# A four-layer graph network kernel: a new order of items on all engines, the x low part on VectorE, x blocks requested a group earlier

### What does this kernel compute?

```python
def L0(x, mask, adj):          # 8 heads of 64
    q, k, v = split(x @ W_qkv)
    attn = softmax(q @ k.T * scale, masked) * 0.33
    attn = attn + 0.33 * adj + 0.33 * exp(-adj)     # masked
    return (attn @ v) @ W_out + b_out
def L1(x, adj):                # hypergraph convolution, twice
    H = adj != 0
    conv = lambda x, W, b: Dn * (H @ (Be * (H.T @ (x @ W.T)))) + b
    return conv(layer_norm(relu(conv(x, W1, b1))) * gamma + beta, W2, b2) + x
def L2(x, adj):                # diffusion with 2 steps
    e = leaky_relu(sj[None, :] + si[:, None] + ab, 0.2)
    t = adj * exp(e); t = t / (t.sum(-1) + 1e-12)
    return relu(x @ Wk[0] + bk[0] + (t @ x) @ Wk[1] + bk[1] + (t @ t @ x) @ Wk[2] + bk[2])
def L3(x, adj):
    return relu(concat([x, adj @ x / max(deg, 1e-6)]) @ W3.T)
x = layernorm(x + L0(x, nodemask, adj)); x = layernorm(x + L1(x, adj))
x = layernorm(x + L2(x, adj));           x = layernorm(x + L3(x, adj))
```

### What does the change do?

- The order of the items in a pass changes on all engines. Of the q/k quarters of group s+1, three (0, 1, 2) now run in the pass before, quarter 2 between `T3_(0)` and `T3_(1)`, and only quarter 3 at the head of the pass.
- 16 of the 21 assignments of steady products to PSUM banks change (the diff shows most of them).
- The low part of x (`xT0_lo`) is subtracted on VectorE, behind `z2_`, and no longer on GpSimd. The transpose `xT_` goes from the middle of VectorE's list to its head; `incidence` goes from the head to the end of the pass before.
- SyncE requests the four x blocks of group s+2 in the pass that requests the other inputs of group s+1. At the start the x blocks are requested by ScalarE's queue, and W2 and W1 come earlier on SyncE's.
- Each small product has a semaphore of its own in place of the shared step counters, and the loop variable runs over s (2 to 30), where it ran over the group before.

```diff
-        bank_qk = (4, 0, 3, 0)
+        bank_qk = (3, 5, 1, 5)
-        bank_AT = 4
+        bank_AT = 2
-        bank_PT = (1, 2)
-        bank_PV = (6, 6)
-        bank_y0 = (5, 2)
-        bank_ax = (2, 7)
-        bank_h = (4, 7)
-        bank_hT = (0, 4)
-        bank_y1 = (1, 3)
-        bank_xT2 = 7
+        bank_PT = (1, 3)
+        bank_PV = (6, 4)
+        bank_y0 = (0, 5)
+        bank_ax = (0, 4)
+        bank_h = (6, 0)
+        bank_hT = (1, 4)
+        bank_y1 = (5, 3)
+        bank_xT2 = 5
...
-        bank_T3 = (6, 0)
+        bank_T3 = (4, 5)
...
# VectorE
+            def xT0_(i):
+                low_part(xT0[1][:].rearrange("p c g n -> p (c g n)"), xT[:].rearrange("p c b r -> p (c b r)"),
+                         xT0[0][:].rearrange("p c g n -> p (c g n)"), act_xT0, i + 1, dve_xT0)
...
# GpSimd
-                def xlow_():
-
-                    pool.wait_ge(act_xT0, i + 1)
-                    pool.wait_ge(pe_v, i * G)
-                    pool.tensor_tensor(xT0[1][:].rearrange("p c g n -> p (c g n)"), xT[:].rearrange("p c b r -> p (c b r)"),
-                                       xT0[0][:].rearrange("p c g n -> p (c g n)").bitcast(F32), ALU.subtract)\
-                        .then_inc(pool_xT0, 1)
```

More of the change, by code:

```diff
@@ L263, in gnn_stack_kernel @@
             sem("pool_" + n) for n in ("resid1", "rsh", "rs1", "rs2", "rs3", "aT"))
[L264 to L284, removed]
+        (dve_cnt, dve_Be0, dve_dsafe, dve_drec, dve_rl, dve_bn0, dve_bnh, dve_bn1, dve_gmax, dve_den, dve_rden, dve_bn2,
+         dve_degb, dve_y3, dve_bn3) = (
+            sem("dve_" + n) for n in ("cnt", "Be0", "dsafe", "drec", "rl", "bn0", "bnh", "bn1", "gmax", "den", "rden", "bn2",
+                                      "degb", "y3", "bn3"))
+        pool_gate0 = sem("pool_gate0")
+        pool_sc = [sem("pool_sc%d" % n) for n in range(5)]
         raw = wqkv_raw
@@ L349, in after, with live @@
                 eng.wait_ge(done, group * per + count)
+        def live(group, first):
+            return not isinstance(group, int) or first <= group < ITERS
         def x_block(i, k):
@@ L413, in store_group, with loads @@
                 sp.dma_start(og[:, bass.ds(j * G, G), :], xout[:]).then_inc(y_out, 16)
[L415 to L418, removed]
+            def loads(s):
+                load_ablk(s + 1)
+                load_x(s + 1)
+                load_mask(s + 1)
+                load_adj(s + 1)
+            load_xblk(1)
+            load_xblk(2)
+            loads(0)
+            load_xblk(3)
+            loads(1)
+            with sp.Fori(2, ITERS - 2) as s:
+                store_group(s - 2)
+                load_xblk(s + 2)
+                loads(s)
+            store_group(ITERS - 4)
+            loads(ITERS - 2)
+            store_group(ITERS - 3)
             store_group(ITERS - 2)
@@ new lines, in group @@
+            def group(s):
+                if live(s, 1):
+                    after(pe, dve_o3, 2, s - 2, 2)
+                    qk_(s, 3)
+                if live(s - 1, 0):
+                    h_(s - 1, 0)
+                    h_(s - 1, 1)
+                if live(s, 1):
+                    S_(s, 0)
+                if live(s - 1, 0):
+                    hT_(s - 1, 0)
+                if live(s, 1):
+                    S_(s, 1)
+                if live(s - 1, 0):
+                    hT_(s - 1, 1)
+                    hw_(s - 1, 0)
+                    hw_(s - 1, 1)
+                    y1_(s - 1, 0)
+                if live(s, 1):
+                    v_(s, 0)
+                if live(s - 1, 0):
+                    after(pe, act_exp, 4, s, 2)
+                    y1_(s - 1, 1)
+                if live(s, 1):
+                    v_(s, 1)
+                if live(s - 1, 0):
+                    xT2_(s - 1)
+                if live(s, 1):
+                    PT_(s, 0)
+                if live(s - 1, 0):
+                    Z_(s - 1, 0)
+                    Z_(s - 1, 1)
+                    si_(s - 1, 0)
+                    si_(s - 1, 1)
+                if live(s, 1):
+                    after(pe, act_Z1, 2, s - 1, 1)
+                    PV_(s, 0)
+                if live(s + 1, 2):
+                    after(pe, act_Z2, 2, s - 1, 1)
+                    after(pe, dve_Z2, 2, s - 1, 1)
+                    qk_(s + 1, 0)
+                if live(s - 1, 0):
+                    T1_(s - 1, 0)
+                if live(s + 1, 2):
+                    qk_(s + 1, 1)
+                if live(s - 1, 0):
+                    after(pe, dve_z0, 2, s - 1, 2)
+                    T1_(s - 1, 1)
+                if live(s, 1):
+                    after(pe, act_qk, 4, s + 1, 1)
+                    PT_(s, 1)
+                if live(s - 1, 0):
+                    T2_(s - 1, 0)
+                if live(s, 1):
+                    W_(s, 0)
+                if live(s - 1, 0):
+                    after(pe, dve_o2, 2, s - 1, 1)
+                    T2_(s - 1, 1)
+                    xT3_(s - 1, 0)
+                if live(s, 1):
+                    PV_(s, 1)
+                if live(s - 1, 0):
+                    Z3_(s - 1, 0)
+                    xT3_(s - 1, 1)
+                if live(s, 1):
+                    W_(s, 1)
+                if live(s - 1, 0):
+                    Z3_(s - 1, 1)
+                    T3_(s - 1, 0)
+                if live(s, 1):
+                    AT_(s)
+                if live(s + 1, 1):
+                    qk_(s + 1, 2)
+                if live(s - 1, 0):
+                    T3_(s - 1, 1)
+                if live(s, 1):
+                    ax_(s, 0)
+                    ax_(s, 1)
@@ L807, in _ @@
             first()
+            group(0)
             set_up_done(pe)
[L809 to L813, removed]
+            group(1)
+            with pe.Fori(2, ITERS - 1) as s:
+                group(s)
+            group(ITERS - 1)
+            group(ITERS)
         @block.scalar
@@ new lines, in group @@
+                if live(s, 1):
+                    carry(s)
+                if live(s + 1, 2):
+                    qk_(s + 1, 1)
+                if live(s, 1):
+                    OT_(s, 1)
+                    BHT_(s)
+                if live(s - 1, 0):
+                    x3_(s - 1, 0)
+                    xT3_(s - 1, 1)
+                    Z3_(s - 1, 0)
+                    x3_(s - 1, 1)
+                    Z3_(s - 1, 1)
+                if live(s, 1):
+                    AT_(s)
+                    x1_(s, 0)
+                    x1_(s, 1)
+                    ax_(s, 0)
@@ L1105, in _ @@
             first()
+            group(0)
             set_up_done(act)
-            group(1, 0, 2)
-            with act.Fori(1, ITERS - 2) as j:
-                group(j + 1, j, j + 2)
-            group(ITERS - 1, ITERS - 2, None)
-            group(None, ITERS - 1, None)
+            group(1)
+            with act.Fori(2, ITERS - 1) as s:
+                group(s)
+            group(ITERS - 1)
+            group(ITERS)
         @block.vector
@@ new lines, in norm_, with OT_ @@
+            def norm_(i, t, half):
+                dve.wait_ge(pool_gate, i + 1)
+                dve.wait_ge(dve_rl, i * 2 * G + 2 * t + half + 1)
+                for h in range(half * (HEADS // 2), (half + 1) * (HEADS // 2)):
+                    last = dve.scalar_tensor_tensor(prob[:, t, h, :], prob[:, t, h, :], rl[:, t, h:h + 1], gate[:, t],
+                                                    ALU.mult, ALU.add)
+                last.then_inc(dve_attn, 1)
+            def OT_(i, t):
+                low_part(oT[1][:, t].rearrange("p k n -> p (k n)"), PS[:, bank_PV[t], :],
+                         oT[0][:, t].rearrange("p k n -> p (k n)"), act_OT, i * G + t + 1, dve_OT)
@@ new lines, in group @@
+            def group(s):
+                if live(s - 1, 0):
+                    degb_(s - 1)
+                    hb_(s - 1, 0)
+                if live(s + 1, 2):
+                    xT_(s + 1)
+                if live(s - 1, 0):
+                    hb_(s - 1, 1)
+                    bnh_(s - 1, 0)
+                if live(s, 1):
+                    max_(s, 0)
+                if live(s - 1, 0):
+                    mvh_(s - 1, 0)
+                    bnh_(s - 1, 1)
+                    hT_(s - 1, 0)
+                if live(s, 1):
+                    cnt_(s)
+                if live(s - 1, 0):
+                    hT_(s - 1, 1)
+                if live(s, 1):
+                    Dsum_(s, 0)
+                if live(s - 1, 0):
+                    hw_(s - 1, 0)
+                    mvh_(s - 1, 1)
+                if live(s, 1):
+                    max_(s, 1)
+                    rl_(s, 0, 0)
+                if live(s - 1, 0):
+                    hw_(s - 1, 1)
+                if live(s, 1):
+                    norm_(s, 0, 0)
+                    rl_(s, 0, 1)
+                if live(s - 1, 0):
+                    y1_(s - 1, 0)
+                    bn1_(s - 1, 0)
+                    y1_(s - 1, 1)
```

(133 more changed lines are left out.)

983 lines of the change are left out of this document (340 added, 643 removed).

### What did one profiled run look like?

How to read it: one execution, slowest core, us unless ns; L and a number is a source line. 1 busy time by engine, 2 the same in 40 slices (tenths; PEclk the granted TensorE clock), 3 DMA queues, 4 the chain that set the end, 5 groups by cost and what they waited for, 6 DMA issues and landing times.

```text
span 1319.6 us, 33509 instructions
## 1 busy us (share of the span) xinstructions
PE 1242.3 (94%) x9397; PEld 1092.9 (83%) x9397; DVE 1116.4 (85%) x3431; ACT 959.8 (73%) x2774; POOL 534.5 (41%) x1158
## 2 busy tenths in 40 slices
PE   5799999999999999999999999999999999999995
PEld 4588888888888888888888888888888888888874
DVE  3788888988888898888898888898888888888885
ACT  4477777777777777777777777777777777777773
POOL 3234434334434333444334444434443433344432
PEclk9899999999999999999999999999999999999998
DMA  8001111011111011111011111101111101111000
GB/s 233 19 13 38 37 37 31 14 32 33 37 37 35 12 33 31 37 37 36 21 24 29 37 37 37 28 17 29 37 37 37 33 12 34 32 37 37 16 9 9
DMA packets 146695, 45.14 MB, mean 34 GB/s; under 512 B 110576, under 2 KB 145520, under 8 KB 146672
## 3 DMA queue, kind: packets, MB, share of 16 engines
q1 hardware_dynamic: 145088, 44.07, 14.5%
q0 software_dynamic: 176, 0.52, 0.1%
q10 hardware_dynamic: 1408, 0.27, 0.1%
HBM read 36.45 MB, written 8.39 MB: 34 GB/s over the span
## 4 chain that ended last, share of the span: by engine, by line
PE 83%; DVE 10%; ACT 3%; issue 2%; SPq 1%; DMA 0%; POOL 0%; DVEq 0%; POOLq 0%; ACTq 0%
PE PS L427 14%; PE PS L431 13%; PE PS L428 13%; DVE prob L1287 5%; PE PS L502 5%; PE PS L556 5%; PE PS L506 5%; PE PS L503 5%; PE PS L536 4%; PE PS L546 4%; PE PS L592 3%; PE PS L576 2%; PE PS L606 2%; PE PS L528 2%; ACT zb_hi L983 1%
## 5 line engine op out<-in xcount | busy, mean ns | idle before, releaser
L1724 POOL TENSOR_TENSOR rs<-mv,eps_c 128x1 f32<-128x1 f32 x256 | 59.7, 233 | 555.2 <-DVE mv L1201 555.2
L1728 POOL TENSOR_TENSOR rs<-rs,mhalf 128x1 f32<-128x1 f32 x320 | 176.5, 551 | 25.3
L888 ACT ACTIVATE prob<-PS,neg_max 128x128 f32<-128x128 f32 x512 | 179.6, 416 | 2.0 <-DVE neg_max L1274 2.0
L1287 DVE SCALAR_TENSOR_TENSOR prob<-prob,rl,gate 128x128 f32<-128x128 f32 x512 | 176.5, 406 | 1.5
L502 PE MATMUL PS<-xT_hi,wqk_hi 128*128 128x256 f32 x512 | 141.0, 297 | 0.0
L503 PE MATMUL PS<-xT_hi,wqk_lo 128*128 128x256 f32 x512 | 134.7, 285 | 0.0
L888 ACT ACTIVATION_READ_ACCUMULATOR prob<-PS,neg_max 128x1 f32 x512 | 131.5, 257 | 0.0
L506 PE MATMUL PS<-xT_lo,wqk_hi 128*128 128x256 f32 x512 | 103.8, 285 | 0.0
L1321 DVE SCALAR_TENSOR_TENSOR hid<-PS,Dn,b_bc 128x512 f32<-128x512 f32 x64 | 48.0, 751 | 65.9 <-PE PS L431 65.9
L1734 POOL TENSOR_SCALAR rs<-mv,rs 128x1 f32<-128x1 f32 x256 | 81.2, 317 | 53.0 <-POOL rs L1728 52.6
L502 PEld LDWEIGHTS PS<-xT_hi,wqk_hi 128*128 128x128 f32 x512 | 98.3, 192 | 5.3 <-issue 5.0
(11 more groups left out here) (223 smaller groups left out, 4236.9 us busy)
## 6 DMA issues: line engine op xcount, KB each, us to landing
xblk<-in_x_dram SPq DMA_DIRECT2D x128, 64.0 KB, 2.5
xin<-in_x_dram SPq DMA_DIRECT2D x32, 256.0 KB, 2.8
out_dram<-xout SPq DMA_DIRECT2D x32, 256.0 KB, 2.2
adj_in<-in_adj_dram SPq DMA_DIRECT2D x32, 128.0 KB, 2.1
ablk<-in_adj_dram SPq DMA_DIRECT2D x128, 32.0 KB, 1.9
wrow<-in_adj_dram SPq DMA_DIRECT2D x32, 128.0 KB, 4.5
wqkv_raw<-in_L_gnn_W_qkv_dram SPq DMA_DIRECT2D x1, 1536.0 KB, 7.4
w_raw<-in_L_gnn_W_dram SPq DMA_DIRECT2D x3, 512.0 KB, 5.2
```

The costliest lines, as they stand in the source:

```text
L888: last = act.activation(prob[:, t, h, :], PS[:, bank, k * P:(k + 1) * P], ACT.Exp, bias=neg_max[:, t, h:h + 1], accum_out=row_sum[:, t, h: ...
L1287: last = dve.scalar_tensor_tensor(prob[:, t, h, :], prob[:, t, h, :], rl[:, t, h:h + 1], gate[:, t], ALU.mult, ALU.add)
L1728: return pool.tensor_tensor(rs[:, n, g, 1:2], rs[:, n, g, 0:1], mhalf[:], ALU.pow)
```

### How long did it take before?

| | |
|---|---|
| median of 3 runs | 1321.21 us |
| profiled execution, time / span | 1321.37 / 1319.6 us |
| TensorE (PE) busy | 1242.3 us, 94% |
| VectorE (DVE) busy | 1116.4 us, 85% |
| ScalarE (ACT) busy | 959.8 us, 73% |
| GpSimd (POOL) busy | 534.5 us, 41% |
| chain that ended last | PE 83%, DVE 10%, ACT 3%, issue 2% |
| DMA | mean 34 GB/s |

### What did the forecast say?

TensorE was taken to set the pace, busy 38.85 of each 40 us. The sum was 1321 - 23 - 11.5 + 15 + 3 - 3 = 1301 us, with 1279 to 1321 in 8 of 10 cases.

### Faster or slower?

New time over old: 0.9717, so faster.

| | before | after |
|---|---|---|
| median | 1320.64 us (1319.53 to 1321.63, 4 runs) | 1283.3 us (1282.46 to 1283.97, 4 runs) |
| ratio, 95% interval | | 0.9717 (0.97 to 0.9734) |
| profiled span | 1319.6 us | 1281.4 us |

A forecast was written before the change was run, and what follows sets the result against it.

The forecast's parts named there:

- the moves of the subtraction and of the x transpose: VectorE before `sji`: taking both out of that stretch brings VectorE there over 1 us earlier, ending the 0.77 us wait, -23 us.
- both waits: TensorE's named waits: `sji`, 0.77 us a group, gone for -23 us; `zb_lo`, 0.39 us, covered by the q/k quarter, -11.5 us.
- a perfect order: TensorE in the steady groups: with its amount of work otherwise unchanged, about 34 us is the most that could return.
- The new wait in front of the attention scores: TensorE before `S_(0)`: waits 0.4 to 0.85 us for mask rows, `mbc` and a `qk` eviction; taken as 0.5 us in 30 groups, +15 us.
- the earlier weight requests: At the kernel's start: requesting weights earlier may save 3 us.
- The later alphas: Alphas, now behind the subtraction, come later and may cost 0.1 us a group, +3 us.

### Why was the prediction right, and where its terms were off?

The forecast was 1301 us in a range of 1279 to 1321, faster with a chance of 0.83. The kernel takes 1283.3 us against 1320.64: the side was right, the time lies in the range, and the gain was put at 20 us where it is 37.3.

**The main cause** is that VectorE no longer comes late to `sji`, the small product for which TensorE waits in each group. With only the x low part moved from GpSimd to VectorE, the old kernel takes 1291.96 us against 1319.84, which is three quarters of the gain. What made VectorE late was shown by a run that added to that kernel a GpSimd subtraction of 1.42 us whose result nobody reads: four attention products on VectorE went from 1.14 to 2.18 us and the time back to 1322.29 us. The prediction said this, from the one place in which the two stood beside each other. The rest of the gain comes from the q/k quarter between `T3_(0)` and `T3_(1)`, with which that kernel takes 1287.46 us, and from the other moves, which were not run one by one.

**The new order does the same by another way, which the prediction did not see.** It credited the moves of the subtraction and of the x transpose. Yet with the low part put back on GpSimd and the rest of the change kept, the kernel takes 1284.73 us. There the attention products have all started before GpSimd's subtraction starts, in all passes but one, and keep their length. So moving the subtraction and the new order are substitutes; their gains don't add. The transpose was not needed for `sji`: the wait was gone in the old kernel with the transpose still in its place. Put back to the middle of VectorE's list in the new kernel, it costs 5 us (1288.36 us), by a wait of the weight loads for another product.

**The step that failed is the size of both waits.** The prediction priced them by the idle time that the profile names, 0.77 us a group for `sji` (-23 us in all) and 0.39 us for `zb_lo` (-11.5 us), the low part for which the last product of `T3_(1)` waits. It took their sum, 34 us, for all that a perfect order could return; the 30 passes got 44.3 us shorter. A matmul's busy time overlaps that of its neighbours, and in the overlap lies the rest: before, the two transposes of `sji` start at 674.62 and 675.66 us, 1.04 us apart, and the profile calls 0.77 us of it idle; without the wait both take 0.38 us together, against 0.27 us for one, so that they start 0.11 us apart. Taken from such starts, the steady pass is accounted for (us a group, before and after):

| stretch | before | after | difference |
|---|---|---|---|
| first `sji` transpose to the product with v | 1.29 | 0.31 | -0.98 |
| first product of `T3_(1)` to the first `ax` product | 1.11 | 0.36 | -0.75 |
| the eight `ax` products | 0.94 | 0.82 | -0.12 |
| first scores, q/k products | 0.99 | 1.42 | +0.43 |

Together 1.42 of the 1.44 us by which the pass got shorter. The `sji` wait was thus worth 0.98 us a group and not 0.77; with only the low part moved the pass was 1.01 us shorter. The `zb_lo` wait was worth 0.75 us and not 0.39, nearly double. With the q/k quarter put back to its old place in the new kernel, the pass is 0.75 us longer too, 22 us in all, but there other waits came and went, and the figures agree by chance. TensorE's busy time by stretch rose from 38.85 to 39.84 us of 40, which is 1 us, where the pass got 1.44 us shorter.

**The new wait in front of the attention scores was put at 0.5 us a group (+15 us), and it is there at nearly that price.** The prediction named its chain: last layer norm, last output, mask, q/k eviction, scores. After the change it is TensorE's only regular named wait, 0.16 us a group, but from start to start it costs 0.43 us. With the mask rows made before the last output and the eviction ahead of the mask columns, it is gone: the pass fell from 37.80 to 37.36 us, and the kernel to 1270.67 us, 12.6 us less. With only the low part and the quarter moved in the old kernel, TensorE waited 0.59 us a group there, for the mask rows (0.65 us from start to start); so the other moves of the order take a third of it away.

**The start was given the wrong sign.** The prediction let the earlier weight requests save 3 us; the first pass ends 5.5 us later. TensorE waits 4.6 us before its first q/k products, whose x blocks now come by ScalarE's queue; since the weights' transposes in front of them come 3.2 us earlier, these products start 1.4 us later than before and not 4.6. It then waits 2.8 us for an eviction that frees a bank, newly shared by the transposes of the attention. With the x blocks back on SyncE's queue and that eviction ahead of other work, the first pass was 6.0 us earlier and the kernel took 1279.97 us. The two were not run apart; in that trace the first scores are 2.4 us earlier, ahead of anything that the eviction's place touches, so this part is the x blocks'.

**Nothing was found for the rest.** The later alphas (+3 us) made TensorE wait in one group only. Requesting the x blocks at the end of the pass left 1284.17 us. Splitting the shared step counters of the old kernel gave 1324.62 us, 4.8 us more; the private semaphores of the change were not tried alone, nor were the new banks.

In the sum, 16.5 us of steady gain foreseen were 44.3, and 3 us foreseen at the start were -5.5. The two waits were put about 18 us too low (34.5 us foreseen, 52 by the starts), and the start took 8.5 us back: two errors that partly cancel, so that the forecast came nearer than its terms deserve.

### What carries over to other kernels?

Where a product on VectorE with two inputs in SBUF takes four times its usual time, look at what GpSimd runs in the same microsecond, before looking at semaphores: here it was enough to move either the GpSimd operation or the products. The idle time that a profile names in front of a matmul was less than the loss in all three steady waits here (0.77 for 0.98 us, 0.38 for 0.75, 0.16 for 0.43), so price a wait in a steady stream of matmuls by the distance of the starts, against the same pair where nothing waits. The trace of before has such pairs already. When a chain of small operations on a side engine ends last, look for an item in it that needs nothing from that chain (here the mask rows) and put it where that engine waits anyway.

### What did the hardware show that was not expected?

One GpSimd subtraction of 128x512 (1.42 us) held up a VectorE product of 0.34 us until it took up to 1.40 us, in every group, though they share no data. It held up only the product that started 0.17 us behind it: one that had started 0.10 us before it kept its 0.34 us, and a VectorE product with one of its two wide inputs in PSUM, started 0.17 us behind the same subtraction, kept its 0.48 us. A GpSimd operation on one column takes up to 0.62 us beside attention products and 0.27 us in most other places, in the kernel before as well as after; whether that is the same collision is not shown, as another one beside such products takes 0.27 us. And removing a named TensorE wait of 0.16 us a group (with 0.35 us on its weight loads) shortened the pass by 0.44 us.
